# Ternary feed-forward weights turned by DMA transposes and copied home by GpSimd, in a cross-attention and feed-forward kernel

## The edit

The turns on TensorE, their identity matrix in bf16 and the four evictions are gone. The sync queue issues two DMA transposes instead, each of 128 x 2048 bf16, one when the first 8 chunks are stored and one when all 16 are, both into the tile `WvT`, which is free by then. GpSimd copies the turned tiles home in eight pieces of 128 x 512 from bf16 to f32r, one at the end of each step from 24 to 31.

```diff
--- before.py
+++ after.py
@@ -62,7 +62,6 @@
 
         gg = sb("gg", [P, 1])
         ident = sb("ident", [P, P])
-        identb = sb("identb", [P, P], bf16)
         ones = sb("ones", [P, 1])
         mhalf = sb("mhalf", [P, NT])
 
@@ -131,6 +130,7 @@
         Wql = [kept(place, n + 1) for place, n in homes]
 
 
+        turned = WvT[:, :, :].rearrange(flat3).bitcast(bf16).rearrange("p (w n r) -> p w n r", w=2, r=P)
         fpr = [place.rearrange(flat3).rearrange("p (n k) -> p n k", k=GROUP) for place in (WvT[:, :, :], Wor[:, H // 2:H, :])]
 
 
@@ -194,8 +194,7 @@
         t_dif = sem("t_dif")
         t_done = sem("t_done")
         w_turned = sem("w_turned")
-        wT_act = sem("wT_act")
-        wT_dve = sem("wT_dve")
+        wT_done = sem("wT_done")
 
         wqh_done = sem("wqh_done")
         wql_done = sem("wql_done")
@@ -258,7 +257,8 @@
         ww_banks = [bO, bY, bT[1], bO, bY, bO, bY, bY]
 
         WW_FREE = [0, 0, 0, 1, 2, 4, 5, 7]
-        wt_banks = [bB, bA, bB, bA]
+        W1_AT = [24, 25, 26, 27]
+        W2_AT = [28, 29, 30, 31]
         f_banks = [[bS[0], bS[1]], [bO, bY]]
 
         FS_AFTER = [13, 15]
@@ -350,6 +350,11 @@
                                  W_fc.rearrange("(j p) d -> p j d", p=P)).then_inc(s_ffn[0], 16)
             sp.dma_start(fpr[1].rearrange(flat3).rearrange("p (t h) -> p t h", t=KC),
                          W_proj.rearrange("(t p) h -> p t h", p=P)).then_inc(s_ffn[1], 16)
+            wt_flat = wt[:, :, :].rearrange(flat3)
+            for m in range(2):
+                sp.wait_ge(t_done, (m + 1) * CHUNKS // 2)
+                half = wt_flat[:, m * KC * HID:(m + 1) * KC * HID]
+                sp.dma_start_transpose(turned[:, m, :, :], half).then_inc(w_turned, 16)
             for n in range(T4 // 2):
                 sp.wait_ge(yo_done, n + 1)
                 sp.dma_start(out_v[:, 2 * n:2 * n + 2, :], yo[:, 2 * n:2 * n + 2, :]).then_inc(s_out, 16)
@@ -363,13 +368,11 @@
         @block.gpsimd
         def _(gp):
             gp.memset(ident[:, :], 0.0).then_inc(s_mem, 1)
-            gp.memset(identb[:, :], 0.0).then_inc(s_mem, 1)
             gp.memset(mhalf[:, :], -0.5).then_inc(s_mem, 1)
             gp.memset(ones[:, :], 1.0).then_inc(s_const, 1)
-            gp.wait_ge(s_mem, 3)
-            for m in (ident, identb):
-                gp.affine_select(out=m[:, :], in_=m[:, :], compare_op=ALU.not_equal, fill=1.0,
-                                 base=0, pattern=[[-1, P]], channel_multiplier=1).then_inc(s_const, 1)
+            gp.wait_ge(s_mem, 2)
+            gp.affine_select(out=ident[:, :], in_=ident[:, :], compare_op=ALU.not_equal, fill=1.0,
+                             base=0, pattern=[[-1, P]], channel_multiplier=1).then_inc(s_const, 1)
 
             def ln_rstd(call, b, rows=1):
                 s = slice(b * QT, (b + rows) * QT)
@@ -425,6 +428,24 @@
                 gp.wait_ge(ch_done, b + 1)
                 s = slice(KT * b, KT * (b + 1))
                 gp.tensor_tensor(cl[:, s, :], ct[:, s, :], ch[:, s, :].bitcast(f32), ALU.subtract).then_inc(cl_done, 1)
+
+            def w1_home(k):
+                if k == 0:
+                    gp.wait_ge(w_turned, 16)
+                    gp.wait_ge(q_done, STEPS - PAIRS + 2)
+                c, half = divmod(k, 2)
+                tiles = turned[:, 0, :, :].rearrange("p (j c) r -> p c j r", c=KC)[:, c, half * HT // 2:(half + 1) * HT // 2, :]
+                dst = w1T[:, c, half * HID // 2:(half + 1) * HID // 2].rearrange("p (j r) -> p j r", r=P)
+                gp.tensor_scalar(dst, tiles, 1.0, 1.0, ALU.mult, ALU.mult).then_inc(wT_done, 1)
+
+            def w2_home(k):
+                if k == 0:
+                    gp.wait_ge(w_turned, 32)
+                    gp.wait_ge(q_done, STEPS - PAIRS + 4)
+                c, half = divmod(k, 2)
+                s = slice(half * HT // 2, (half + 1) * HT // 2)
+                tiles = turned[:, 1, c * HT:(c + 1) * HT, :][:, s, :]
+                gp.tensor_scalar(w2T[:, s, c * P:(c + 1) * P], tiles, 1.0, 1.0, ALU.mult, ALU.mult).then_inc(wT_done, 1)
 
             def ternary(c):
                 p = c % 2
@@ -491,6 +512,10 @@
                     ln_norm(*LN_AT[i], 1)
                 if i in CTX_AT:
                     ctx_low(CTX_AT[i])
+                if i in W1_AT:
+                    w1_home(W1_AT.index(i))
+                if i in W2_AT:
+                    w2_home(W2_AT.index(i))
 
             def rsqrt_f(g):
                 gp.wait_ge(fv_done, g + 1)
@@ -598,11 +623,6 @@
                 act.activation(WWh[:, 2 * n:2 * n + 2, :].rearrange(flat3), ww_banks[n][:, :],
                                ACT.Copy).then_inc(wwh_done, 1)
 
-            def weights(n):
-                act.wait_ge(w_turned, n + 1)
-                act.activation((w1T[:, n, :] if n < 2 else w2T[:, 4 * (n - 2):4 * (n - 2) + 4, :].rearrange(flat3)),
-                               wt_banks[n][:, :].bitcast(bf16), ACT.Copy).then_inc(wT_act, 1)
-
             def relu(m):
                 act.wait_ge(f1_done, m + 1)
                 if m >= 2:
@@ -625,7 +645,7 @@
                 if m == 2 * HT - 1:
                     act.activation(sTh[:, j, :], bank_[:, :], ACT.Copy).then_inc(sh_done, 1)
 
-            act.wait_ge(s_const, 3)
+            act.wait_ge(s_const, 2)
             act.activation(sqj[:, 0, 0:1], ones[:, :], ACT.Exp).then_inc(s_table, 1)
             ctx_hi(0, bS[0][:, 0:KT * P])
             act.wait_ge(s_wq[0], 16)
@@ -661,8 +681,6 @@
                     p_hi(i, 0)
                 if i == 0:
                     ww_hi(5)
-                if i == STEPS - 2:
-                    weights(2)
                 if pair(i):
                     p_hi(i, 1)
                 if pair(i + 1):
@@ -687,8 +705,6 @@
                     ww_hi(7)
                 if pair(i + 3):
                     square_q(i + 3)
-                if i == STEPS - 3:
-                    weights(0)
                 if i + 1 in CTX_AT:
                     ctx_copy(CTX_AT[i + 1])
             relu(1)
@@ -858,26 +874,6 @@
                                      Wor[:, 2 * n + t, :], start=True, stop=True)
                 last.then_inc(ww_done, 1)
 
-            def turn_w(n):
-                if n == 0:
-                    pe.wait_ge(t_done, CHUNKS)
-                    pe.wait_ge(kn_done, STEPS)
-                if n == 1:
-                    pe.wait_ge(xl_done, 6)
-                if n == 2:
-                    pe.wait_ge(wT_act, 1)
-                if n == 3:
-                    pe.wait_ge(wT_dve, 1)
-                dst = wt_banks[n][:, :].bitcast(bf16)
-                for t in range(8):
-                    if n < 2:
-                        src = w1b[:, t, n * P:(n + 1) * P]
-                    else:
-                        j, c = 4 * (n - 2) + t // 2, t % 2
-                        src = w2b[:, c, j * P:(j + 1) * P]
-                    last = pe.transpose(dst[:, t * P:(t + 1) * P], src, identb[:, :])
-                last.then_inc(w_turned, 1)
-
             def h_free(turn):
                 m = turn - 4 - sum(turn - 4 >= fs_turn(g) for g in range(2))
                 if turn - 4 == fs_turn(0):
@@ -888,10 +884,11 @@
             def up(m):
                 g, j = divmod(m, HT)
                 if m == 0:
-                    pe.wait_ge(wT_act, 2)
-                    pe.wait_ge(wT_dve, 1)
+                    pe.wait_ge(wT_done, 4)
+                    pe.wait_ge(kn_done, STEPS)
                 if m == 1:
-                    pe.wait_ge(wT_dve, 2)
+                    pe.wait_ge(qn_done, STEPS)
+                    pe.wait_ge(xl_done, 6)
                 if m == 2:
                     pe.wait_ge(ptl_done[0], STEPS)
                 if m == 3:
@@ -907,7 +904,7 @@
                     last = pe.matmul(dst, w, xTl[:, 2 * g:2 * g + 2, c, :], start=False, stop=c == KC - 1)
                 last.then_inc(f1_done, 1)
 
-            pe.wait_ge(s_const, 3)
+            pe.wait_ge(s_const, 2)
             for n in range(sum(WARM)):
                 if n == WARM[0]:
                     pe.wait_ge(s_c[0], 16)
@@ -932,14 +929,10 @@
             for i in range(-1, STEPS):
                 if pair(i - 1):
                     attend(i - 1, 1)
-                if i == STEPS - 2:
-                    turn_w(1)
                 if pair(i):
                     turn_p(i, 0)
                 if pair(i - 1):
                     project(i - 1, 0)
-                if i == STEPS - 2:
-                    turn_w(2)
                 if pair(i + 1):
                     scores(i + 1, 0)
                 if i == 0:
@@ -956,8 +949,6 @@
                     wv_wo(2)
                 if i == 0:
                     wv_wo(6)
-                if i == STEPS - 2:
-                    turn_w(3)
                 if pair(i):
                     attend(i, 0)
                 if i == STEPS - 2:
@@ -985,8 +976,6 @@
                 if i == -1:
                     wv_wo(3)
                     wv_wo(4)
```

(13 more changed lines are left out.)

## The computation

```python
def attention(h, ctx):                       # h = layernorm(x)
    q = rmsnorm((h @ Wq) by head, gq)
    k = rmsnorm((ctx @ Wk) by head, gk)
    v = (ctx @ Wv) by head
    return (softmax(q @ k.T / sqrt(128)) @ v) @ Wo

def ternary(w):                              # in groups of 64 along a row
    wb = bfloat16(w)
    scale = max(mean(abs(wb)), 1e-8)
    return clip(round(wb / scale), -1, 1) * scale

x = x + attention(layernorm(x), ctx)
h = square(relu(layernorm(x) @ ternary(W_fc).T))       # W_fc 1024 x 256
x = x + rms_norm(h) @ ternary(W_proj).T                # W_proj 256 x 1024
```

## Baseline

| | |
|---|---|
| time, median of 3 | 332.36 us (331.64 to 332.73) |
| span of the profiled execution | 329.9 us |
| TensorE matmul busy | 319.2 us (97%) |
| TensorE weight load busy | 311.0 us (94%) |
| VectorE busy | 270.0 us (82%) |
| ScalarE busy | 268.3 us (81%) |
| GpSimd busy | 211.8 us (64%) |
| chain of waits: TensorE, VectorE, issue, ScalarE, DMA, GpSimd | 86%, 5%, 2%, 2%, 2%, 1% |
| granted TensorE clock | nine tenths or more in every slice |

### One profiled run, no edit

One profiled execution on the slowest core, in us unless ns is written; L12 is line 12 of the kernel. 1 busy time (PEld: TensorE's weight loads), 2 busy tenths in 40 slices (PEclk: granted clock), 3 DMA queues, 4 the chain that ended last, 5 costly groups with the idle time before them and its releaser, 6 DMA issues.

```text
span 329.9 us, 8010 instructions
## 1 busy us (share of the span) xinstructions
PE 319.2 (97%) x2597; PEld 311.0 (94%) x2597; DVE 270.0 (82%) x567; ACT 268.3 (81%) x1054; POOL 211.8 (64%) x306
## 2 busy tenths in 40 slices
PE   7799999999999999999999999999999999998994
PEld 7798899999999999999999999999999998987894
DVE  3567688977989878888898788888987878779975
ACT  3888788888888898888898888888888888686761
POOL 4686689848886685666666856666668563225762
PEclk9999999999999999999999999999999999999998
DMA  6982415000000000000000000000000000000003
GB/s 183 354 253 64 138 49 170 9 0 3 0 2 4 0 2 0 3 1 3 3 0 2 1 2 2 2 2 0 3 0 3 3 1 2 0 2 0 3 0 127
DMA packets 10536, 11.51 MB, mean 35 GB/s; under 512 B 768, under 2 KB 9984, under 8 KB 10496
## 3 DMA queue, kind: packets, MB, share of 16 engines
q1 hardware_dynamic: 10208, 11.01, 10.5%
q10 hardware_dynamic: 288, 0.00, 0.0%
HBM read 9.96 MB, written 1.05 MB: 33 GB/s over the span
## 4 chain that ended last, share of the span: by engine, by line
PE 86%; DVE 5%; issue 2%; ACT 2%; DMA 2%; POOL 1%; SPq 1%; POOLq 0%; ACTq 0%; DVEq 0%
PE bT L805 8%; PE bO L713 5%; PE bS L713 5%; PE bY L713 5%; PE bA L713 5%; PE bA L715 5%; PE bO L715 5%; PE bA L714 4%; PE bO L714 4%; PE bY L715 4%; PE bY L714 4%; PE bS L714 4%; PE bS L715 4%; PE bT L782 4%; PE bT L771 4%
## 5 line engine op out<-in xcount | busy, mean ns | idle before, releaser
L420 POOL TENSOR_SCALAR Pr<-Pr,rs 128x256 f32<-128x256 f32 x128 | 65.8, 526 | 51.4 <-DVE rs L1121 45.7
L570 ACT ACTIVATE Pr<-bS,nb 128x256 f32<-128x256 f32 x128 | 59.3, 474 | 0.0
L415 POOL TENSOR_TENSOR rr<-sse,mhalf 128x8 f32<-128x8 f32 x30 | 50.0, 1667 | 2.5
L578 ACT ACTIVATE PTh<-bT 128x512 fp32r<-128x512 f32 x64 | 39.6, 618 | 11.2 <-PE bT L805 11.2
L1114 DVE TENSOR_REDUCE nb<-bS 128x2 f32<-128x512 f32 x64 | 44.1, 689 | 5.5 <-PE bS L715 2.0
L1075 DVE TENSOR_TENSOR PTl<-bT,PTh 128x512 fp32r<-128x512 f32 x64 | 43.6, 681 | 0.6 <-ACT PTh L578 0.5
L584 ACT ACTIVATE Oh<-bO 128x256 fp32r<-128x256 f32 x64 | 25.5, 399 | 21.7 <-PE bO L715 21.6
L713 PE MATMUL bY<-WWh,Oh 128*128 128x256 f32 x128 | 41.3, 323 | 0.0
L1075 DVE TENSOR_TENSOR Ol<-bO,Oh 128x256 fp32r<-128x256 f32 x64 | 26.9, 420 | 17.0 <-ACT Oh L584 16.9
L713 PE MATMUL bO<-PTh,ch 128*128 128x256 f32 x128 | 39.0, 305 | 0.2
L805 PE MATMUL bT<-ident,Pr 128*128 128x128 f32 x256 | 38.4, 272 | 0.0
(11 more groups left out here) (209 smaller groups left out, 1139.4 us busy)
## 6 DMA issues: line engine op xcount, KB each, us to landing
Wqr<-in_L_xattn_Wq SPq DMA_DIRECT2D x8, 256.0 KB, 3.8
Wor<-in_L_xattn_Wo SPq DMA_DIRECT2D x2, 1024.0 KB, 10.1
Wkr<-in_L_xattn_Wk SPq DMA_DIRECT2D x8, 128.0 KB, 3.0
Wvr<-in_L_xattn_Wv SPq DMA_DIRECT2D x2, 512.0 KB, 7.3
WvT<-in_L_ffn_W_fc SPq DMA_DIRECT2D x1, 1024.0 KB, 5.7
Wor<-in_L_ffn_W_proj SPq DMA_DIRECT2D x1, 1024.0 KB, 7.0
out<-xn SPq DMA_DIRECT2D x4, 256.0 KB, 2.2
xt<-in_x SPq DMA_DIRECT2D x1, 768.0 KB, 12.9
```

The costliest lines, as they stand in the source:

```text
L415: gp.tensor_tensor(rr[:, :], sse[:, :], mhalf[:, 0:2 * UT], ALU.pow).then_inc(r_done, 1)
L420: last = gp.tensor_scalar(Pr[u][:, t, :], Pr[u][:, t, :], rs[u][:, t:t + 1], 1.0, ALU.mult, ALU.mult)
L570: last = act.activation(Pr[u][:, t, :], bS[u][:, t * SKV:(t + 1) * SKV], ACT.Exp, bias=nb[u][:, t:t + 1], scale=1.0, accum_out=su[u][:, t: ...
L578: act.activation(PTh[u][:, :, :].rearrange(flat3), bT[u][:, :], ACT.Copy).then_inc(pth_done[u], 1)
```

## Expected

The prediction took TensorE, working 97% of the span, to bound the kernel: 332.4 - 1.8 (turns gone) + 4.8 (late norms) - 0.3 (absorbed) = 335.1 us. Predicted 335 us, range 330.4 to 345.

## Measured

Faster: a run takes 0.51% less time than it did.

The changed kernel takes 330.31 us (330.14 to 331.63), against 332.24 us before on the same chip: a ratio of 0.9949, 95% interval 0.9933 to 0.9966. It is faster by 1.9 us by the medians; the two profiled spans are 1.6 us apart.

The account below looks back on a forecast made before the run.

Parts of the forecast that it names:

- TensorE's time in the turns: Four groups of ternary-weight turns on TensorE's chain, 0.45 us each; without them the chain is 1.8 us shorter.
- the landing time of the second transpose: DMA issued after the last ternary chunk is stored at 266.4 us; estimated 9 us, making the norms 4.8 us late.
- those 0.29 us: Late start of the last norms on GpSimd; the prediction let some 0.3 us of such lateness be absorbed.
- The price of a late landing: GpSimd's wait stands in front of the chain through VectorE's query scaling: 4.8 us late, some 0.3 us absorbed.
- The evictions: Four evictions on ScalarE and VectorE go; those engines have idle time there, so nothing was counted for them.
- The strongest way to the other side: Transpose lands within 4.2 us, GpSimd never waits, 1.8 us of TensorE time saved: 330.6 us; faster was given 0.3.

## Review

### Why the prediction was wrong

The prediction was 335 us, slower; the kernel takes 330.3 us and is faster.

**The main cause of the gain is TensorE's time in the turns.** With the 32 turns alone put back, and no evictions, the kernel takes 332.35 us instead of 330.31 us: all of the gain is gone. In the trace, TensorE needs 7.62 us from the turn of the last keys to the feed-forward's first matmul with the turns, evictions or not, and 5.63 us in the changed kernel, 1.99 us less. Of these, 0.28 us go to a later start and 0.11 us to a new wait, so that the profiled spans are 1.6 us apart. The prediction had this mechanism and priced it at 4 x 0.45 = 1.8 us. It measured 2.0 us, 0.5 us a group: the term was a tenth too small. From start to start the four groups take 1.73 us; the other 0.26 us are on the instructions beside them: 0.09 us ahead of the first, and 0.17 us behind the third and the fourth, where an f32 matmul holds the next one off by 0.20 and 0.21 us in place of 0.12 us.

**The step that failed is the landing time of the second transpose.** The prediction found rightly that the first copy home stands ahead of the last norms in GpSimd's order, and that the data had to land within about 4.2 us of the last store. It then put the landing at 9 us, from a guess that short pieces would be slow. It landed 4.3 us after its issue. The pieces were short indeed: the page counts 4160 more packets under 512 bytes with the two transposes (4928 against 768), some 250 bytes each. What failed is the step from short pieces to 9 us. GpSimd waited 1.14 us, most of it idle time anyway, and the norms started 0.29 us late in place of the forecast 4.8 us. The row that the prediction quoted, a plain load of twice the size in 5.7 us, bounded the transpose better than the guess did: half the bytes, and a quarter less time. Other plain loads on the page of the kernel before took longer, 512 KB 7.3 us and 1024 KB 7.0 to 10.1 us, but other loads were under way with them; the load of 5.7 us had the queue to itself, as the transpose did. The second transpose moved 285 GB/s in its best microsecond (269 to 270 us), and that plain load 381 GB/s in its own (38 to 39 us), so the transpose reached three quarters of it. The Trainium skill, in "VectorE: DVE Perf Modes", The three transpose paths, gives the crossbar's DMA transpose about 90% of the DMA bandwidth. That is more than these two microseconds show, but like them it speaks against a landing at 9 us.

**What was forecast for those 0.29 us was right, though no row was given for it.** The prediction let 0.3 us of a late landing be absorbed. With the second half's copies a step later, so that nothing waits for the DMA, the kernel takes 330.25 us, the same. TensorE then comes to the last scores earlier, but their keys are split at the same time (low part from 277.69 us, against 277.71 us), and it waits for them.

**The price of a late landing was set too low.** The prediction took a delay of the norms to pass to the end one for one. With another transpose of 512 KB ahead of the second one, the copy home was 2.8 us later and the kernel took 334.77 us, 4.46 us more. TensorE stood still for 2.55 us and again for 0.85 us, and the granted clock fell to 0.50, which is 1.2 GHz of 2.4, from 279 to 282 us. This agrees with the Trainium skill, "TensorE: Matmul & The Clock Gate", Part 1, by which "the default state is throttled, and activity releases the throttle". The changed kernel has the second of these gaps too (0.80 us), at a granted clock of 1.00; the gap of 2.55 us is new. From the turn of the last keys to the feed-forward's first matmul TensorE took 6.94 us in place of 5.63 us, which adds 1.3 us to the 2.8. For a landing at 9 us I estimate from these figures 330.3 + (4.8 - 0.3) + 1.3 = 336 us, so the loss would have been above the forecast, too; no run shows it.

**The evictions were rightly counted as nothing, but only beside the turns.** With the turns in place and no evictions the time is that of the kernel before (332.35 and 332.24 us). With evictions in place and no turns it is 330.89 us, 0.58 us above the kernel after, 0.98 us by the stretch in the trace. ScalarE's copy delays the split of the last keys by 0.9 us, and TensorE, which no longer has turns to do in that time, waits 0.78 us for it. So with the turns gone and such copies in place of the evictions the gain is only 332.24 - 330.89 = 1.35 us by the times, and 20.22 - 19.47 = 0.75 us by the trace from the norms of step 30 to the feed-forward's first matmul; it takes both to reach 1.9 us.

The strongest way to the other side, as the prediction told it, was a landing within 4.2 us, no wait on GpSimd, and 330.6 us. What came is close to that: a landing just past the limit, a wait that cost nothing at the end, and 330.3 us.

What stays open is why an f32 matmul behind a group of turns holds the next one off longer, and why starts differ by up to 0.35 us between runs (the kernel with the evictions put back is that much early already at 32 us). No run was made for either.

### What to carry to other kernels

When a transfer stands in an engine's fixed order, work out the latest landing that costs nothing from the idle time in front of the next link of the chain, and then bound its duration by the nearest transfer in the trace, one that had the queue to itself as the new one will, before guessing from its shape: here 4.2 us were free, and 512 KB turned in 4.3 us. When work leaves the bounding engine, look at what it was hiding on the others, as four evictions that cost nothing beside the turns cost 0.6 to 1.0 us without them. Price a stall of TensorE above its own length where the clock may fall behind it: behind a gap of 2.55 us it fell here, and a delay of 2.8 us became 4.1 us in the trace and 4.5 us by the times.

### What the runs showed of the hardware

- A DMA transpose of 128 x 2048 bf16 (512 KB) within SBUF landed 4.3 us after its issue (both of them; 4.2 to 4.4 us in the other runs), while the sync queue itself spent 2.0 and 2.8 us on issuing one. Two in a row landed about 3 us apart. In its best microsecond the second one moved 285 GB/s, and a plain load of 1024 KB 381 GB/s.
- A group of eight bf16 turns of 128 x 128 on TensorE took 0.42 to 0.45 us from its start to the next, and the f32 matmul behind the third and the fourth group held the next one off by 0.20 and 0.21 us, in place of 0.12 us without the group.
- With TensorE idle for 2.55 us, at work for about a microsecond and idle for 0.85 us, the granted clock fell to 0.50 for 3 us. Where only a gap of 0.80 us stood, it stayed at 1.00.
- While the second transpose ran, the instructions of GpSimd kept their duration: 0.94 us for a pair of probability scalings at 268.8 us, the same as in the kernel before at the same place.
- A GpSimd copy of 128 x 512 took 0.62 us from bf16 to f32r, as long as one from f32 to f32 in the kernel before. With eight of them, and without the two instructions for the bf16 identity, GpSimd was busy 4.0 us longer. They delayed norms by 0.2 and 0.3 us in steps 25 and 27, which was caught up within the step.
